# Padding the 24-row operands of two bf16 matmuls to 128 partitions

## The chip, the core and the metric

The kernel runs on one core of one Trainium2 chip. The metric is the device time of one execution in microseconds (us), here of the single core. Before the change three runs took 709.11, 709.21 and 713.2 us, a median of 709.21 us.

## What is computed

A block of four layers over x, eight sequences of 256 tokens with 128 channels (2048 tokens, all float32). Each layer adds its result to x, and each first normalizes x over the channels:

```
x = x + state_space(layernorm(x))      # gated linear recurrence
x = x + moe(layernorm(x))              # 8 experts, top 2, plus a shared one
x = x + attention(layernorm(x))        # 16 heads of 8 channels
x = x + moe(layernorm(x))              # the same weights again

# moe, per token:
scores = softmax(x @ w_router.T); w, idx = top_k(scores, 2); w = w / (w.sum() + 1e-20)
cw     = (one_hot(idx, 8) * w[..., None]).sum()          # 8 routing weights, 2 of them not zero
y      = sum_e cw[e] * (silu(x @ wg[e]) * (x @ wu[e])) @ wd[e]     # 176 hidden columns each
y      = y + (silu(x @ wg_s) * (x @ wu_s)) @ wd_s
```

The change concerns the two moe layers alone, and in them how `cw` reaches the hidden activations.

## The kernel before

**Tiling.** The tokens are cut into 4 chunks of 512 columns (`CHUNKS`, `CHUNK`). In a moe layer the hidden columns of all nine experts stand side by side, 9 x 176, cut into 13 blocks of 128 (`KT = 13`). The first 11 blocks (`ROUTED = 11`) hold only routed experts. Channels or hidden columns lie on the 128 partitions and tokens run along the free dimension.

**One step.** A moe layer, `feed_forward`, is 4 chunks of 13 steps. Every float32 product of a step is split in three fp32r matmuls (`split3`, lines 191 to 193): high times high, low times high, high times low. Step k of chunk c is, on TensorE:

1. `gate(k)`: three matmuls into bank k % 2 (block 12 into bank 4). It waits for the silu of step k - 2, which frees the bank.
2. `up(k)`: three matmuls into bank 2 + k % 2 (block 12 into bank 5). It waits for `h` of step k - 2, VectorE's reading of that bank.
3. `spread_weights(k)`, line 1233, for k below 11: one bf16 matmul. It multiplies `SEL`, a 0/1 matrix that says which expert a hidden column belongs to, with `CWT`, the routing weights with tokens along the free dimension, and so repeats each token's weight on the 128 partitions of the block.
4. `down(k - 3)`: three matmuls that add to the output in bank 6. It waits for the low part of the hidden block (`lo`).

The routing weight is kept to float32 precision as three bf16 parts, so the contraction of the spread is 3 x 8 = 24 rows. The other engines follow: ScalarE takes the silu of the gate (line 1023); VectorE multiplies it with the spread weight (line 776), then with `up` (line 781, which signals `h`); ScalarE rounds that product to fp32r (line 1009); GpSimd computes the rest (line 379, `lo`).

**Routing of the next chunk.** It is worked in between the steps: VectorE normalizes chunk c + 1 after step 0, TensorE turns it after step 1 (line 1182) and computes the router's logits after step 4 (line 1188). ScalarE takes the exponential after the silu of step 5 and the cast behind it (line 995). VectorE finds the largest scores after step 6 (`largest_scores`, lines 728 to 732) and the experts after step 7 (`best_experts`, lines 738 to 746). GpSimd makes the masked weights after steps 8 to 10 and writes the three bf16 parts to `cwb` (lines 365 to 372). TensorE turns `cwb` by four bf16 transposes at the end of step 12 (`turn_weights`, line 1197), and ScalarE copies the turned weights from PSUM to `CWT` (line 999).

**Order.** Every engine runs a program that is written out by hand, and semaphores tie them together; nothing is reordered by a scheduler. In the first chunk steps 0 to 3 are arranged differently: the spreads of blocks 0 and 1 stand next to each other. In the last chunk of the first moe layer the first pieces of attention (statistics, Newton steps, normalization, `turn` on line 1114) are worked in between the steps too.

**Loading.** SyncE's queue loads all inputs at the start, `select` (the float32 source of `SEL`, 24 rows of 1408) behind the feed-forward weights and ahead of `expert_no` and the attention weights. VectorE waits for all six feed-forward loads together before line 552, and casts `select` to `SEL` on line 569.

Of the kernel before, what the change touches and what calls it, by code (L numbers as in the profile page):

```python
# [19 lines left out]
BF16 = mybir.dt.bfloat16  # L20
# [5 lines left out]
P = 128  # L26
B, T = 8, 256
TILES = B * T // P
CHUNK = 512
CT = CHUNK // P  # L30
CHUNKS = B * T // CHUNK
TB = T // P
HEADS, HD = 16, 8
E, TOPK, FF = 8, 2, 176
KT = math.ceil((E + 1) * FF / P)
ROUTED = E * FF // P
# [36 lines left out]
def build(nc, x, w_in_out, w_ssm, w_ssm_out, ssm_cols, log_gamma, w_router, w_gate, w_up, w_down,  # L73
          w_qkv, w_pre, w_post, w_attn_out, b_attn_out, rope, ident, select, expert_no, out):
    with ExitStack() as ctx:
        def sb(name, shape, dt=F32):
            return ctx.enter_context(nc.sbuf_tensor(name, shape, dt))
# [11 lines left out]
        F = [sb(f"F{n}", [P, B * T]) for n in range(6)]  # L89
# [17 lines left out]
        WGH, WGL = sb("WGH", [P, KT * P], F32R), sb("WGL", [P, KT * P], F32R)  # L107
        WUH, WUL = sb("WUH", [P, KT * P], F32R), sb("WUL", [P, KT * P], F32R)
        WDH, WDL = sb("WDH", [P, KT * P], F32R), sb("WDL", [P, KT * P], F32R)
        SEL = sb("SEL", [3 * E, ROUTED * P], BF16)  # L110
        EXN = sb("EXN", [P, E])

        early = sb("early", [P, 1])
# [12 lines left out]
        topi = sb("topi", [P, CT, 8], U32)  # L126
        topf = sb("topf", [P, CT, 2])
        rc = [sb(f"rc{n}", [P, CT]) for n in range(5)]
        cwb = sb("cwb", [P, CT, 3, E], BF16)
        CWT = sb("CWT", [3 * E, CHUNKS * CHUNK], BF16)  # L130

        SG = [F[4][:, n * CHUNK:(n + 1) * CHUNK] for n in range(3)]
        HF = [F[5][:, n * CHUNK:(n + 1) * CHUNK] for n in range(4)]
# [11 lines left out]

        RP = [[F[n][:, m * CHUNK:(m + 1) * CHUNK] for m in range(4)] for n in (6, 9)]
        V = F[2][:, :].rearrange("p (t n) -> p t n", n=P)
        SELF = F[5][0:3 * E, 0:ROUTED * P]
        VH, VL = ([sb(f"{name}{n}", [P, TB * P], F32R) for n in range(2)] for name in ("VH", "VL"))
        OT = F[3]  # L150
        QP = [F[7][:, n * T:(n + 1) * T] for n in range(RING)]
# [8 lines left out]
        bank = [PS[:, n * CHUNK:(n + 1) * CHUNK] for n in range(8)]  # L160
# [65 lines left out]


        LOGITS = bank[7][:, 0:CT * E].rearrange("p (t e) -> p t e", e=E)
        TURNED_WEIGHTS = bank[7][0:3 * E, 0:CHUNK // 2].bitcast(BF16)

        def trace_bank(i):

# [45 lines left out]
        def _(sp):  # L278
# [12 lines left out]
                         w_down.rearrange("(k p) n -> p k n", p=P)).then_inc(in_ffn, 16)  # L291
            sp.dma_start(SELF, select).then_inc(in_ffn, 16)
            sp.dma_start(EXN[:, :], expert_no).then_inc(in_ffn, 16)
# [16 lines left out]
        @block.gpsimd  # L310
        def _(pool):
            nc.gpsimd.memset(idle[:, :], 0.0)
            nc.gpsimd.memset(ones[:, :], 1.0).then_inc(ones_ready, 1)
            pool.wait_ge(ones_ready, 1)

# [129 lines left out]
        def _(dve):  # L445
# [118 lines left out]
            for h in range(HALVES):  # L564
# [3 lines left out]
                                        ALU.max).then_inc(SA["delta"], 1)  # L568
            nc.vector.tensor_copy(SEL[:, :], SELF).then_inc(w_hi, 1)
            dve.wait_ge(w_hi, 5)  # L570
# [342 lines left out]
        def _(act):  # L913
# [68 lines left out]
            def feed_forward(f, then=None):  # L982
# [14 lines left out]
                def turned_weights(c):  # L997
                    act.wait_ge(R["cwt"], c + 1)
                    nc.scalar.copy(CWT[:, bass.ts(c, CHUNK)], TURNED_WEIGHTS).then_inc(R["cwT"], 1)

# [108 lines left out]
        def _(pe):  # L1109
# [64 lines left out]
            def feed_forward(f, then=None, before=None):  # L1174
# [17 lines left out]
                def turn_weights(c, with_result):  # L1192
# [3 lines left out]
                    for t in range(CT):  # L1196
                        last = nc.tensor.transpose(TURNED_WEIGHTS[:, t * P:(t + 1) * P], cwb[:, t, :, :], IDB[:, :])
                    last.then_inc(R["cwt"], 1)
# [29 lines left out]
                def spread_weights(c, k):  # L1228

                    if k < ROUTED:  # L1230
                        if k == 0:
                            pe.wait_ge(R["cwT"], c + 1)
                        nc.tensor.matmul(bank[4 + k % 2][:, :], SEL[:, k * P:(k + 1) * P], CWT[:, bass.ts(c, CHUNK)],  # L1233
                                         start=True, stop=True).then_inc(G["cw"], 1)
# [174 lines left out]
def rope_tables():  # L1409

    half = HD // 2
    freq = (np.float32(1.0) / np.float32(10000.0) ** (np.arange(half, dtype=np.float32) / np.float32(half))).astype(np.float32)
    ang = np.arange(T, dtype=np.float32)[:, None] * freq[None, :]
    cos, sin = np.cos(ang).astype(np.float32).T, np.sin(ang).astype(np.float32).T
    cos = np.tile(np.concatenate([cos, cos]), (HEADS, 1))
    sin = np.tile(np.concatenate([-sin, sin]), (HEADS, 1))
    s = np.float32(HD ** -0.5)
    return np.ascontiguousarray(np.concatenate([cos * s, sin * s, cos, sin], axis=1))


def laid_out(L0_attn_a_u, L0_attn_a_W_in, L0_attn_a_W_out, L0_attn_a_Wp, L0_attn_a_bp, L0_attn_a_alpha_log,
             L0_attn_a_delta_bias, L0_attn_a_log_gamma, L0_attn_b_w_qkv, L0_attn_b_w_pre, L0_attn_b_w_post,
             L0_attn_b_w_out, L0_attn_b_b_out, L0_ffn_w_router, L0_ffn_wg, L0_ffn_wu, L0_ffn_wd, L0_ffn_wg_s,
             L0_ffn_wu_s, L0_ffn_wd_s):

    def side_by_side(routed, shared):
        w = np.concatenate([np.transpose(routed, (1, 0, 2)).reshape(P, E * FF), shared], axis=1)
        return np.pad(w, ((0, 0), (0, KT * P - w.shape[1])))

    swap = np.arange(P).reshape(HEADS, 2, HD // 2)[:, ::-1].reshape(P)  # L1430
    q, k, v = (L0_attn_b_w_qkv[:, n * P:(n + 1) * P] for n in range(3))
    down = np.concatenate([L0_ffn_wd.reshape(E * FF, P), L0_ffn_wd_s], axis=0)
    select = np.zeros((3, E, ROUTED * P), np.float32)
    for e in range(E):
        select[:, e, e * FF:(e + 1) * FF] = 1
    named = dict(
        x=L0_attn_a_u.reshape(B * T, P),
        w_in_out=np.stack([L0_attn_a_W_in, L0_attn_a_W_out]),
        w_ssm=np.concatenate([L0_attn_a_Wp.T, L0_attn_a_W_in.T], axis=1),
        w_ssm_out=L0_attn_a_W_out.T,  # L1440
        ssm_cols=np.stack([*L0_attn_a_bp.reshape(3, P), L0_attn_a_alpha_log, L0_attn_a_delta_bias], axis=1),
        log_gamma=np.repeat(L0_attn_a_log_gamma.reshape(1, 1), P, axis=0),
        w_router=L0_ffn_w_router.T,
        w_gate=side_by_side(L0_ffn_wg, L0_ffn_wg_s),
        w_up=side_by_side(L0_ffn_wu, L0_ffn_wu_s),
        w_down=np.pad(down, ((0, KT * P - down.shape[0]), (0, 0))),
        w_qkv=np.concatenate([q, q[:, swap], k, k[:, swap], v], axis=1),
        w_pre=np.repeat(L0_attn_b_w_pre.T, HD, axis=0),
        w_post=np.repeat(L0_attn_b_w_post, HD, axis=0),
        w_attn_out=L0_attn_b_w_out.T,  # L1450
        b_attn_out=L0_attn_b_b_out.reshape(P, 1),
        rope=rope_tables(),
        ident=np.eye(P, dtype=np.float32),
        select=select.reshape(3 * E, ROUTED * P),
        expert_no=np.tile(np.arange(E, dtype=np.float32), (P, 1)),
    )
    return {k: np.ascontiguousarray(v) for k, v in named.items()}


def program(nc, arrays):  # L1460
    args = {k: nc.dram_tensor(k, v.shape, mybir.dt.from_np(v.dtype), kind="ExternalInput").ap() for k, v in arrays.items()}
    out = nc.dram_tensor("out", (B * T, P), F32, kind="ExternalOutput").ap()
    build(nc, out=out, **args)
# [11 lines left out]
```

## Time and profile before

| | us |
|---|---|
| median of three runs | 709.21 |
| span of the profiled execution, first to last instruction | 706.8 |
| TensorE busy in it | 626.1 |
| VectorE busy | 553.6 |
| ScalarE busy | 451.8 |
| GpSimd busy | 361.1 |
| the two moe layers, about 116 to 265 us and 556 to 706.8 us | 149 and 151 |
| attention's heads, about 285 to 545 us | 260 |

PE is TensorE's matmuls, PEld its weight loads, DVE is VectorE, ACT ScalarE, POOL GpSimd, SP SyncE. A matmul's duration in the trace runs from its start to its modelled end, so successive matmuls overlap: the pace is read from the distance between their starts. "24\*128" behind a matmul is the rows and columns of the array that it uses. "issue" as the cause of idle time means that the profile shows nothing that the engine waited for.

### The profile page before, as it was taken

The numbers are of one execution on the slowest core, as the hardware profiler recorded it, in microseconds if no ns is written. First come the engines' busy times: TensorE is split into PE (matmuls) and PEld (weight loads), VectorE is DVE, ScalarE is ACT, GpSimd is POOL, SyncE is SP. The second block draws the span as 40 slices with busy tenths as digits, with TensorE's granted clock in tenths as the row PEclk, the third lists the DMA queues.
The fourth block names the chain that finished last, engine by engine and source line by source line (L and its number), as shares of the span: only waits on it lengthen the run. The fifth ranks groups of instructions, "written<-read, shape, count | busy, mean of one in ns | idle before, by whom it ended". The sixth has DMA issues, their size and how long they took to land.

```text
span 706.8 us, 12674 instructions
## 1 busy us (share of the span) xinstructions
PE 626.1 (89%) x3282; PEld 501.6 (71%) x3282; DVE 553.6 (78%) x1359; ACT 451.8 (64%) x1101; POOL 361.1 (51%) x478
## 2 busy tenths in 40 slices
PE   2643637999999998899999999999999799999997
PEld 2432535566666666799999999999998566666664
DVE  5979898765757979799999989999887876575653
ACT  2353602646464443799999999999997364646443
POOL 0455261464646545766555656566552146464643
PEclk9965555999999999999999999999999799999999
DMA  8000000000000000000000000000000000000001
GB/s 259 7 0 0 1 0 30 2 0 1 0 0 1 0 1 0 1 0 1 0 0 0 0 0 0 0 0 0 0 1 1 0 1 0 1 16 0 15 1 30
DMA packets 6818, 6.60 MB, mean 9 GB/s; under 512 B 1260, under 2 KB 5612, under 8 KB 6788
## 3 DMA queue, kind: packets, MB, share of 16 engines
q1 hardware_dynamic: 6788, 6.26, 3.0%
q8 instruction: 12, 0.20, 0.1%
q14 instruction: 18, 0.15, 0.1%
HBM read 5.21 MB, written 1.05 MB: 9 GB/s over the span
## 4 chain that ended last, share of the span: by engine, by line
PE 77%; DVE 16%; issue 3%; POOL 1%; ACT 1%; DMA 1%; POOLq 0%; SPq 0%; DVEq 0%; ACTq 0%
PE PS L191 17%; PE PS L1353 15%; PE PS L193 14%; PE PS L192 14%; PE PS L1373 8%; PE PS L1233 4%; DVE DIAG L503 1%; PE PS L1188 1%; DVE stats L455 1%; DVE FW L485 1%; DMA X<-x 1%; PE PS L1128 1%; DVE WDH L552 1%; DVE FW L597 1%; DVE F L614 1%
## 5 line engine op out<-in xcount | busy, mean ns | idle before, releaser
L379 POOL TENSOR_TENSOR HL<-F,HH 128x512 fp32r<-128x512 f32 x104 | 134.1, 1290 | 118.7 <-ACT HH L1009 118.7
L1353 PE MATMUL PS<-F,FW 128*128 (+1 forms) x512 | 131.3, 380 | 0.1
L433 POOL TENSOR_TENSOR F<-F,rz 128x256 f32<-128x256 f32 x128 | 78.7, 615 | 102.2 <-DVE rz L876 101.6
L1086 ACT ACTIVATE F<-PS,nmax 128x256 f32<-128x256 f32 x256 | 120.5, 484 | 3.0 <-DVE nmax L885 3.0
L1023 ACT ACTIVATE F<-PS 128x512 f32<-128x512 f32 x104 | 62.2, 598 | 88.6 <-PE PS L193 81.3
L776 DVE TENSOR_TENSOR F<-F,PS 128x512 f32<-128x512 f32 x88 | 60.4, 687 | 66.9 <-PE PS L1233 51.0
L880 DVE TENSOR_TENSOR HL<-PS,HH 128x512 fp32r<-128x512 f32 x128 | 88.5, 691 | 22.7 <-ACT HH L1081 21.2
L191 PE MATMUL PS<-HH,VH 128*128 128x256 f32 x256 | 96.1, 375 | 0.2 <-DVE HL L880 0.2
L1353 PEld LDWEIGHTS PS<-F,FW 128*128 128x128 f32 x512 | 87.6, 190 | 7.1 <-issue 0.3
L781 DVE TENSOR_TENSOR F<-F,PS 128x512 f32<-128x512 f32 x104 | 71.5, 687 | 20.5 <-PE PS L193 14.1
L885 DVE TENSOR_REDUCE nmax<-PS 128x2 f32<-128x512 f32 x128 | 87.1, 681 | 0.1
L1081 ACT CAST HH<-PS 128x512 fp32r<-128x512 f32 x128 | 75.3, 588 | 11.5 <-PE PS L1373 1.1
L427 POOL TENSOR_TENSOR FW<-F,WPRE 128x256 f32 (+1 forms) x128 | 78.4, 613 | 3.0 <-issue 1.0
L1373 PE MATMUL PS<-ID,F 128*128 128x128 f32 x512 | 76.7, 272 | 2.4 <-POOL F L433 1.7
L1009 ACT CAST HH<-F 128x512 fp32r<-128x512 f32 x104 | 63.8, 613 | 17.6 <-DVE F L781 16.7
L192 PE MATMUL PS<-HL,VH 128*128 128x256 f32 x256 | 71.9, 281 | 0.0
L193 PE MATMUL PS<-HH,VL 128*128 128x256 f32 x256 | 71.8, 280 | 0.0
L1092 ACT ACTIVATE F<-F,rz 128x256 f32<-128x256 f32 x128 | 66.4, 519 | 0.0
L891 DVE SCALAR_TENSOR_TENSOR F<-PS,WPOST,F 128x256 f32 (+1 forms) x128 | 61.5, 480 | 0.4 <-PE PS L193 0.4
L1373 PEld LDWEIGHTS PS<-ID,F 128*128 128x128 f32 x512 | 59.2, 140 | 3.2 <-POOL F L433 3.2
L1086 ACT ACTIVATION_READ_ACCUMULATOR F<-PS,nmax 128x1 f32 x256 | 54.1, 211 | 0.0
L191 PEld LDWEIGHTS PS<-HH,VH 128*128 128x128 f32 x256 | 48.3, 189 | 4.9 <-DVE HL L880 1.7
(204 smaller groups left out, 1301.7 us busy)
## 6 DMA issues: line engine op xcount, KB each, us to landing
out<-X SPq DMA_DIRECT2D x4, 256.0 KB, 2.3
FW<-w_gate SPq DMA_DIRECT2D x1, 832.0 KB
FW<-w_up SPq DMA_DIRECT2D x1, 832.0 KB
FW<-w_down SPq DMA_DIRECT2D x1, 832.0 KB
FW<-rope SPq DMA_DIRECT2D x1, 512.0 KB, 3.3
WQ<-w_qkv SPq DMA_DIRECT2D x1, 320.0 KB, 6.5
WS<-w_ssm SPq DMA_DIRECT2D x1, 256.0 KB, 6.0
F<-select SPq DMA_DIRECT2D x1, 132.0 KB
```

The source lines that it names most:

```text
L191: nc.tensor.matmul(out_ap, wh, mh, start=start, stop=False)
L192: nc.tensor.matmul(out_ap, wh, ml, start=False, stop=False)
L193: return nc.tensor.matmul(out_ap, wl, mh, start=False, stop=stop)
L379: nc.gpsimd.tensor_tensor(HL[slot(k, 4)][:, :], HF[slot(k, 3)][:, :], HH[slot(k, 4)][:, :].bitcast(F32), ALU.subtract).then_inc(G["lo"], 1)
L427: nc.gpsimd.tensor_tensor(QP[k][:, :], QT[:, bass.ts(x // HEADS, T)], WPRE[:, bass.ds(x % HEADS, 1)].broadcast_to([P, T]), ALU.mult).then_ ...
L433: nc.gpsimd.tensor_tensor(PN[k][:, T:2 * T], PN[k][:, T:2 * T], rz[k][:, 1:2].broadcast_to([P, T]), ALU.mult).then_inc(SH["pn"], 1)
L880: nc.vector.tensor_tensor(PTL[k][:, :], bank[2 + k % 2][:, :], PTH[k][:, :].bitcast(F32), ALU.subtract).then_inc(SH["lo"], 1)
L885: nc.vector.tensor_reduce(nmax[k][:, :], score_bank(k)[:, :].rearrange("p (i j) -> p i j", j=T), AX.X, ALU.max, negate=True).then_inc(SH[" ...
L1081: nc.scalar.copy(PTH[k][:, :], bank[2 + k % 2][:, :]).then_inc(SH["hi"], 1)
L1086: last = nc.scalar.activation(PN[k][:, i * T:(i + 1) * T], score_bank(k)[:, i * T:(i + 1) * T], ACT.Exp, bias=nmax[k][:, i:i + 1], accum_o ...
L1353: last = nc.tensor.matmul(score_bank(k)[:, i * T:(i + 1) * T], QP[k][:, i * P:(i + 1) * P], KF[:, bass.ts(x // HEADS, T)], start=True, sto ...
L1373: last = nc.tensor.transpose(bank[2 + k % 2][:, j * T + i * P:j * T + (i + 1) * P], PN[k][:, i * T + j * P:i * T + (j + 1) * P], ID[:, :])
```

## The change

The two operands of the spread and the operand of the transposes are made 128 rows (partitions) or columns instead of 24, and the new part is zero. The host pads the array `select` with zero rows. `cwb` is laid out with 16 x 8 = 128 columns for each block of tokens, of which the program still writes the first 24; GpSimd clears the whole of it once at the start. The turned weights, their copy to `CWT`, and `SEL` then have 128 partitions. All other instructions and all waits stay.

```diff
-        SEL = sb("SEL", [3 * E, ROUTED * P], BF16)
+        SEL = sb("SEL", [P, ROUTED * P], BF16)
...
-        cwb = sb("cwb", [P, CT, 3, E], BF16)
-        CWT = sb("CWT", [3 * E, CHUNKS * CHUNK], BF16)
+        cwb = sb("cwb", [P, CT, P // E, E], BF16)
+        CWT = sb("CWT", [P, CHUNKS * CHUNK], BF16)
...
-        SELF = F[5][0:3 * E, 0:ROUTED * P]
+        SELF = F[5][:, 0:ROUTED * P]
...
-        TURNED_WEIGHTS = bank[7][0:3 * E, 0:CHUNK // 2].bitcast(BF16)
+        TURNED_WEIGHTS = bank[7][:, 0:CHUNK // 2].bitcast(BF16)
...
             nc.gpsimd.memset(idle[:, :], 0.0)
+            nc.gpsimd.memset(cwb[:, :, :, :], 0.0)
             nc.gpsimd.memset(ones[:, :], 1.0).then_inc(ones_ready, 1)
...
-    select = np.zeros((3, E, ROUTED * P), np.float32)
+    select = np.zeros((P // E, E, ROUTED * P), np.float32)
     for e in range(E):
-        select[:, e, e * FF:(e + 1) * FF] = 1
+        select[:3, e, e * FF:(e + 1) * FF] = 1
...
-        select=select.reshape(3 * E, ROUTED * P),
+        select=select.reshape(P, ROUTED * P),
```

On TensorE, within a step of the first chunk, the rows before the change are these (the last matmul of `up`, the spread, the three of `down`, the first of the next `gate`; the shape is that of the moving operand):

```order
L193 MATMUL PS<-XH,WUL 128x512
L1233 MATMUL PS<-CWT,SEL 24x512
L191 MATMUL PS<-HH,WDH 128x512
L192 MATMUL PS<-HL,WDH 128x512
L193 MATMUL PS<-HH,WDL 128x512
L191 MATMUL PS<-XH,WGH 128x512
```

After the change the same place reads:

```order
L193 MATMUL PS<-XH,WUL 128x512
L1234 MATMUL PS<-CWT,SEL 128x512
L191 MATMUL PS<-HH,WDH 128x512
L192 MATMUL PS<-HL,WDH 128x512
L193 MATMUL PS<-HH,WDL 128x512
L191 MATMUL PS<-XH,WGH 128x512
```

Nothing has moved; only the spread's rows went from 24 to 128. On GpSimd the start of the program reads after the change:

```order
L312 MEMSET idle 128x3
L313 MEMSET cwb 128x512
L314 MEMSET ones 128x128
L318 ISA
L318 TENSOR_TENSOR WSL<-WS,WSH 128x512
```

Of these the second row is new, and `ones` comes behind it.

## Rows read from the trace of the kernel before

**Rows 1.** The page: the span, and the ending chain by line.
```profile
span 706.8 us, 12674 instructions
PE PS L191 17%; PE PS L1353 15%; PE PS L193 14%; PE PS L192 14%; PE PS L1373 8%; PE PS L1233 4%; DVE DIAG L503 1%; PE PS L1188 1%; DVE stats L455 1%; DVE FW L485 1%; DMA X<-x 1%; PE PS L1128 1%; DVE WDH L552 1%; DVE FW L597 1%; DVE F L614 1%
```

**Rows 2.** One chunk: its us, then PE, PEld, DVE, ACT, POOL busy, granted clock, DMA.
```profile
168.60:203.70 35.10, 35.10 (x152) 23.96 (x150) 22.50 (x56) 19.63 (x33) 18.95 (x25) 1.00 0.00 0
```

**Rows 3.** Line 1233 alone: matmuls (ns min/median/max), idle us and times before it.
```profile
L1233 PE MATMUL PS<-CWT,SEL x88: 374/385/385, 126.0 to 693.2; 24*128 24x512 bf16 x44, 24*128 x44
  issue: 30.3, 84
```

**Rows 4.** Timeline of TensorE's matmuls: start us, duration us, line, tiles.
```profile
173.12 0.40 PE L193 MATMUL PS<-XH,WUL 128*128 x1
173.45 0.39 PE L1233 MATMUL PS<-CWT,SEL 24*128 x1
173.76 0.51 PE L191 MATMUL PS<-HH,WDH 128*128 128x512 f32 x1
174.10 0.40 PE L192 MATMUL PS<-HL,WDH 128*128 128x512 f32 x1
174.34 0.40 PE L193 MATMUL PS<-HH,WDL 128*128 128x512 f32 x1
```

**Rows 5.** Timeline of TensorE's weight loads in the same step [idle before].
```profile
173.44 0.09 PEld L1233 LDWEIGHTS PS<-CWT,SEL 24*128 24x128 bf16 x1 [0.36 <-issue]
...
174.34 0.59 PEld L1252 LDWEIGHTS PS<-ID,FW 128*128 128x128 f32 x4
```

**Rows 6.** Matmul timeline: `up(10)` of that chunk, then two adjoining spreads of chunk 0.
```profile
183.51 0.39 PE L191 MATMUL PS<-XH,WUH 128*128 x1
...
183.97 0.40 PE L193 MATMUL PS<-XH,WUL 128*128 x1
...
126.00 0.60 PE L1233 MATMUL PS<-CWT,SEL 24*128 24x512 bf16 x2
126.53 0.66 PE L1182 MATMUL PS<-ID,FW 128*128 128x128 f32 x4
```

**Rows 7.** Matmul timeline: last matmul ahead of line 1197, second one behind.
```profile
189.32 0.40 PE L193 MATMUL PS<-HH,WDL 128*128 128x512 f32 x1
...
190.31 0.39 PE L192 MATMUL PS<-XL,WGH 128*128 x1
```

**Rows 8.** ScalarE's timeline: the silu of step 5.
```profile
170.26 0.60 ACT L1023 ACTIVATE F<-PS 128x512 f32<-128x512 f32 x1 [2.40 <-PE PS L193]
```

**Rows 9.** VectorE's timeline: first product of step 6, last product of step 8.
```profile
174.93 0.69 DVE L776 TENSOR_TENSOR F<-F,PS 128x512 f32<-128x512 f32 x1 [2.25 <-ACT F L1023]
...
182.38 0.69 DVE L781 TENSOR_TENSOR F<-F,PS 128x512 f32<-128x512 f32 x1
```

**Rows 10.** Start of chunk 0 on TensorE: `up(2)` after its wait.
```profile
127.96 0.50 PE L191 MATMUL PS<-XH,WUH 128*128 128x512 f32 x1 [0.77 <-DVE F L781]
```

**Rows 11.** Last chunk of the first moe layer: spread 2, normalization for attention, its turn.
```profile
231.79 0.39 PE L1233 MATMUL PS<-CWT,SEL 24*128 24x512 bf16 x1
241.75 1.11 DVE L485 TENSOR_SCALAR FW<-X,mv,rs 128x128 f32<-128x128 f32 x4
243.32 0.60 PE L1114 MATMUL PS<-ID,FW 128*128 128x128 f32 x4
```

**Rows 12.** The start: clearing `ones`, TensorE's first matmul, VectorE's line 552.
```profile
0.78 0.20 POOL L313 MEMSET ones<- 128x128 f32 x1
3.79 1.23 PE L1119 MATMUL PS<-WN 128*128 128x128 f32 x4 [3.79 <-DMA lg<-log_gamma]
26.11 1.02 DVE L552 CAST WGH<-FW 128x1664 fp32r<-128x1664 f32 x1
```

**Rows 13.** Two stretches of the start; the last two columns: DMA share, GB/s.
```profile
14.00:18.00 4.00, 1.67 (x7) 1.08 (x5) 2.77 (x17) 0.00 (x0) 0.00 (x0) 1.00 1.13 258
19.00:20.00 1.00, 0.20 (x1) 0.20 (x2) 1.00 (x5) 0.00 (x0) 0.00 (x0) 1.00 0.03 8
```

## The prediction, made before the changed kernel was timed

> **What bounds the kernel now.** I read the page first, then the busy time by stretch, then the chain of work that ended last, and then the timelines of single steps. The span is 706.8 us, and the median of the runs, 709.21 us, stands 2.4 us above it; I take the same 2.4 us for after. The ending chain is mostly TensorE's, and line 1233, the spread, has 4% of it [rows 1]. Within the moe layers TensorE is the bound outright: one chunk takes 35.1 us and TensorE is busy for all of it, while VectorE has 22.5, ScalarE 19.6 and GpSimd 19.0 us of work, at the full granted clock, 1.00 [rows 2].
>
> Next, what a spread costs on TensorE. The distance between starts is the pace. Between the first and third matmul of `up(10)` it is 0.46 us for two, so 0.23 us a matmul [rows 6]. Around a spread, from the last matmul of `up` to the second of `down`, it is 174.10 - 173.12 = 0.98 us for three [rows 4]. The spread itself is not slow: two of them next to each other take 0.53 us up to the next matmul, of which the second has the 0.31 us that a spread has elsewhere (173.76 - 173.45), so the first takes 0.22 us [rows 4, 6]. Three matmuls without a disturbance would take 0.23 + 0.22 + 0.23 = 0.68 us. So **each spread costs a toll of 0.30 us** beside its own slot.
>
> The weight loads show where it is. The spread's load begins at 173.44, together with its matmul, after 0.36 us in which the load path waited for nothing that the profile shows ("issue"). The load for line 1252, whose tiles are 128\*128 like those of its neighbours, begins at 174.34, exactly when the matmul ahead of it begins, and is hidden under it [rows 4, 5]. The idle time with cause "issue" stands before 84 of the 88 spreads [rows 3]. Both edges pay: 0.10 on entering (0.33 instead of 0.23), 0.09 on leaving (0.31 instead of 0.22), and 0.11 before the second matmul (0.34 instead of 0.23), 0.30 in all [rows 4]. I read this as a change of the array's shape from 128\*128 to 24\*128 and back, over which weights aren't loaded ahead.
>
> The Trainium skill, TensorEngine Tiling (Array Packing), section Key Properties, states this as a rule: changing the tiling mode drains the engine. The trace agrees as far as 0.30 us a spread goes. Another sentence of the skill speaks against the change: the table at the end of TensorE: Matmul & The Clock Gate (Why this matters for your kernels) has a matmul of 32 rows take as long as one of 128; by that alone the time would stay at 709.2 us, and this is the second rival below.
>
> **The change part by part.**
>
> 1. *The spreads.* All become 128\*128, like their neighbours. If the toll goes, 88 x 0.30 = 26.4 us less work on TensorE. The matmul's slot goes by its 512 columns, which stay.
>
> 2. *The turning of the weights*, eight groups of four transposes, 128\*24 now. From the last matmul ahead to the second behind the group takes 0.99 us [rows 7]. Without a toll, and with the four loads at 0.09 us each (the only bf16 load there is [rows 5]), it would be 0.23 + 0.36 + 0.23 = 0.82. The bounds are a gain of 0.30 (the toll of a spread) and, with loads of 0.15 us, a quarter of the 0.59 us of line 1252's four [rows 5], a loss of 0.07. I take a gain of 0.1, in six groups on the path: 0.5 us.
>
> 3. *Where other engines are late next.* `up(10)` waits for the last product of step 8, `h(8)`. In three chunks of each layer the routing of the next chunk lies ahead of it on ScalarE and VectorE. The silu of step 5 starts at 170.26; behind it come the exponential with two table loads, the silu of step 6, the scores and the experts; `h(8)` ends at 182.38 + 0.69 = 183.07 [rows 8, 9]. TensorE has no part in this stretch of 12.81 us, so it doesn't shrink: VectorE waits in it for ScalarE (2.25 us), not for a spread. `up(10)` starts at 183.51, 13.25 us after 170.26 [rows 6, 8]. Five spreads lie between (5 to 9), so TensorE would want it after 13.25 - 1.50 = 11.75 us. With 0.04 us for the signal it must wait 12.85 - 11.75 = 1.10 us. Six chunks: **6.6 us given back**. The wait begins as soon as the toll saved is over 0.08 us a spread (5 x 0.08 = 0.40, the slack of today).
>
> 4. *Chunk 0.* There `up(2)` already waits 0.77 us for VectorE [rows 10], which works through statistics and normalization, and the next `up` follows VectorE too. Three spreads of each layer (0 to 2) gain nothing: 6 x 0.30 = 1.8 us. The bounds are 0 and two times a few spreads more; the others of that chunk are TensorE's own.
>
> 5. *The last chunk of the first layer.* Between spread 2, at 231.79, and the turn for attention, at 243.32, VectorE works without a pause until its normalization ends at 242.86 [rows 11]. That is 11.07 us and the signal, 11.11; TensorE now needs 11.53, and 11.53 - 1.50 = 10.03 with five tolls less: 1.1 us given back.
>
> 6. *The clearing of `cwb`*, 512 bf16 columns. The nearest row is that of `ones`, 128 columns in 0.20 us; four times that is 0.8 us. `ones` is then there at about 1.8 us, and TensorE's first matmul isn't before 3.79 [rows 12]. Hidden; uncovered it would be 0.2 to 0.8 us.
>
> 7. *The load of `select`* grows from 24 to 128 rows of 5.6 KB, 0.57 MB more. The queues move 258 GB/s up to about 18 us and are all but empty from 19 on [rows 13], so they end 2.2 us later, at about 21 us. VectorE's first cast of the feed-forward weights begins at 26.11 [rows 12]. Hidden with 5 us to spare; uncovered it is at most 2.2 us.
>
> 8. *The cast to `SEL` and ScalarE's copy of the turned weights* have as many elements per partition as before. More partitions cost nothing in any pair of rows that I have; I take zero.
>
> Sum: 26.4 + 0.5 - 6.6 - 1.8 - 1.1 = 17.4 us. Span 706.8 - 17.4 = 689.4, median **691.8 us**, 2.5% less.
>
> **The rivals.**
>
> *The toll is only partly the shape's.* In this trace the only bf16 matmuls are also the only ones that aren't 128\*128; a change of type between fp32r and bf16 may have its share. If half of it stays, 88 x 0.15 = 13.2 us are to be had, the wait at `up(10)` is 5 x 0.15 - 0.40 = 0.35 us (six times, 2.1), chunk 0 keeps 0.9 and attention's turn 0.3: about 10 us, 699 us.
>
> *Nothing changes.* The toll is wholly that of the type, and the padding doesn't do its work: 709 us. For it speaks the same mixing of two causes. Against it: weights of float32 transposes are loaded ahead among fp32r matmuls [rows 5], so TensorE does go from one kind of number to another without a toll, though not to a two-byte one.
>
> *The full gain.* The waits of 3 and 5 don't come, because something in ScalarE's and VectorE's stretch shortens as well: 709.2 - 26.9 = 682.3. Against it stands that the stretch waits for no matmul.
>
> *Slower.* The toll stays, and the load that it exposes grows with the rows: 0.09 us now for the bf16 load [rows 5], 0.15 if it came to that of the 128-row loads of line 1252 (a quarter of 0.59 us). 88 x 0.06 + 32 x 0.06 = 7.2 us, 716.4 us. From 0.06 us a load on it is over 1% slower. Against it: it needs both that the shape has no part in the toll and that rows cost time in a load.
>
> **How the numbers follow.** Chances: the forecast 0.70 (687 to 697, by the bounds of parts 2 to 5), half a toll 0.10, nothing 0.13, the full gain 0.04, slower 0.03. A difference of about 1%, 7 us, is what a measurement of this kernel can tell from no change. Faster by more than that: 0.70 + 0.04 + 0.07 of the half case = 0.81; within 1%: 0.13 + 0.03 = 0.16; slower: 0.03. The range from 684 to 703 us takes in the forecast and the half case and leaves out less than 0.2.
>
> **What would show it.** Right: the loads of line 1234 begin under the matmul ahead, and the idle time with cause "issue" before them is gone; last `up` to second `down` takes 0.68 us instead of 0.98; a middle chunk takes about 33 us instead of 35.1 (11 x 0.30 less, 1.1 back); there is a new idle time of about 1.1 us before `up(10)`, ended by VectorE's line 781. Wrong: distances of 0.98 us as before (type, not shape); distances of 0.68 without the waits (part 3 misread), or with more of them at other steps; a weight load of line 1234 longer than 0.09 us.

## The result, and the profile after

The changed kernel takes 690.13 us, the median of four runs (689.34 to 690.64), against 709.55 us of the kernel before, measured with it: a ratio of 0.9728 with a 95% interval of 0.9705 to 0.975. The forecast was 691.8 us in a range from 684 to 703. In the profiled executions the span, from the first to the last instruction, is 687.5 us instead of 706.8 [rows 1], 19.3 us less.

From the page of the changed kernel: the span, the busy time of the engines, the chain that ended last, by engine and by line (all lines from 313 on stand one line later than before).

```profile
span 687.5 us, 12655 instructions
PE 598.7 (87%) x3262; PEld 497.8 (72%) x3282; DVE 552.4 (80%) x1359; ACT 452.6 (66%) x1101; POOL 361.8 (53%) x479
...
PE 66%; DVE 23%; issue 5%; ACT 3%; DMA 1%; POOL 1%; POOLq 0%; SPq 0%; DVEq 0%; ACTq 0%
PE PS L1354 16%; PE PS L191 13%; PE PS L193 12%; PE PS L192 12%; PE PS L1374 8%; DVE F L777 2%; DVE F L782 1%; PE PS L1234 1%; DVE DIAG L504 1%; PE PS L1189 1%; DVE FW L486 1%; DVE stats L456 1%; DMA X<-x 1%; DVE topi L739 1%; DVE nt L480 1%
```

The spread, 4% of the chain before [rows 1], is down to 1%, and VectorE's two products (lines 777 and 782), which weren't among the large shares, are now on the chain. Around a spread the starts of TensorE's matmuls stand like this (timeline of the matmuls: start, duration, line, tiles):

```profile
160.53 0.40 PE L193 MATMUL PS<-XH,WUL 128*128 x1
160.77 0.39 PE L1234 MATMUL PS<-CWT,SEL 128*128 x1
160.81 0.58 PE L191 MATMUL PS<-HH,WDH 128*128 128x512 f32 x1
161.23 0.39 PE L192 MATMUL PS<-HL,WDH 128*128 128x512 f32 x1
```

From the last matmul of `up` to the second of `down` it is 161.23 - 160.53 = 0.70 us, where it was 0.98 [rows 4]. The toll of a spread was 0.28 us, and it is gone. It is gone at all of them: where the place between `up` and `down` is undisturbed (82 of the 88 spreads), the distance is 0.985 us in the mean before and 0.698 after, 0.287 less. (This profile has the weight loads of all 88 spreads but the matmuls of only 68; around the 20 that weren't recorded the distance is 0.70 us too.) The weight loads of the same place:

```profile
160.77 0.10 PEld L1234 LDWEIGHTS PS<-CWT,SEL 128*128 128x128 bf16 x1 [0.27 <-issue]
160.78 0.20 PEld L191 LDWEIGHTS PS<-HH,WDH 128*128 128x128 f32 x1
161.00 0.19 PEld L192 LDWEIGHTS PS<-HL,WDH 128*128 128x128 f32 x1
```

The load of line 1234 still begins with its matmul, after 0.27 us of idle time with cause "issue" (0.36 before [rows 5]). What has changed is what comes behind: the next load begins at once, 0.01 us later.

The new wait is at `up(10)`. TensorE's, VectorE's and ScalarE's timelines of one chunk (in brackets the idle time before, and what ended it):

```profile
177.37 0.39 PE L193 MATMUL PS<-XH,WGL 128*128 x1
178.66 0.50 PE L191 MATMUL PS<-XH,WUH 128*128 x1 [0.90 <-DVE F L782]
179.00 0.39 PE L192 MATMUL PS<-XL,WUH 128*128 x1
```
```profile
177.92 0.69 DVE L782 TENSOR_TENSOR F<-F,PS 128x512 f32<-128x512 f32 x1
```
```profile
165.80 0.60 ACT L1024 ACTIVATE F<-PS 128x512 f32<-128x512 f32 x1 [2.11 <-PE PS L193]
```

The silu of step 5 starts at 165.80 and `h(8)` ends at 177.92 + 0.69 = 178.61, 12.81 us later, which is exactly the length it had before [rows 8, 9]. `up(10)` starts 0.05 us behind it. TensorE could have started at 177.37 + 0.23 = 177.60, so it starts 1.06 us late (of which the profile shows 0.90 as idle, since a matmul's end is modelled), and the first load after the wait isn't hidden (0.34 us to the next matmul instead of 0.23): 1.17 us in all. The six waits show 0.96, 0.90, 0.83, 0.96, 0.84 and 0.83 us of idle time, so six of them cost 7.0 us.

Busy time by stretch, from logits to logits, for the same two chunks of the first layer; the columns are those of [rows 2]. Before:

```profile
133.88:168.46 34.58, 34.58 (x145) 23.53 (x144) 21.80 (x55) 19.74 (x33) 19.16 (x25) 1.00 0.00 1
168.46:203.52 35.06, 35.06 (x150) 23.92 (x149) 22.45 (x55) 19.63 (x33) 18.91 (x25) 1.00 0.00 0
```

After:

```profile
131.53:164.01 32.48, 31.52 (x143) 23.51 (x144) 21.70 (x55) 19.91 (x34) 19.15 (x25) 1.00 0.00 1
164.01:196.87 32.86, 31.96 (x146) 23.90 (x148) 22.31 (x56) 19.77 (x33) 18.90 (x25) 1.00 0.00 1
```

A chunk is 2.1 to 2.2 us shorter, and TensorE, busy throughout before, now stands still for 0.9 to 1.0 us in each.

### The profile page after: what moved, and what is told of

Same layout as the page of the kernel before. It is cut to its first block, busy times and chain, and to the rows that moved or that the text cites. A ratio compares the mean times of both kernels' runs of the same rounds, so it can differ in the third digit from the quotient of the medians.

```text
span 687.5 us, 12655 instructions
## 1 busy us (share of the span) xinstructions
PE 598.7 (87%) x3262; PEld 497.8 (72%) x3282; DVE 552.4 (80%) x1359; ACT 452.6 (66%) x1101; POOL 361.8 (53%) x479
## 4 chain that ended last, share of the span: by engine, by line
PE 66%; DVE 23%; issue 5%; ACT 3%; DMA 1%; POOL 1%; POOLq 0%; SPq 0%; DVEq 0%; ACTq 0%
PE PS L1354 16%; PE PS L191 13%; PE PS L193 12%; PE PS L192 12%; PE PS L1374 8%; DVE F L777 2%; DVE F L782 1%; PE PS L1234 1%; DVE DIAG L504 1%; PE PS L1189 1%; DVE FW L486 1%; DVE stats L456 1%; DMA X<-x 1%; DVE topi L739 1%; DVE nt L480 1%
## 5 line engine op out<-in xcount | busy, mean ns | idle before, releaser
L191 PE MATMUL PS<-HH,WDH 128*128 128x512 f32 x104 | 56.8, 547 | 1.5 <-POOL HL L380 1.5
```

What stands on the lines that cost most here:

```text
L191: nc.tensor.matmul(out_ap, wh, mh, start=start, stop=False)
```

## Where the 19.3 us of the profile are

A moe layer is measured here from VectorE's first reading of the logits (line 720 before, 721 after) to its last residual (line 766 or 767), from start to start. The kernels of the other rows are described under the experiments.

| kernel | first layer, us | second layer, us | both |
|---|---|---|---|
| before | 146.8 | 145.3 | 292.1 |
| changed | 138.9 | 136.2 | 275.1 |
| changed, second profile | 139.0 | 136.3 | 275.3 |
| spread_only | 139.5 | 136.7 | 276.2 |
| turn_only | 146.1 | 144.6 | 290.7 |
| rows64 | 146.1 | 144.6 | 290.7 |
| rows96 | 139.0 | 136.3 | 275.4 |
| f32r_24rows | 154.2 | 149.6 | 303.8 |
| f32r_128rows | 139.0 | 136.3 | 275.3 |
| no_exp | 135.4 | 132.8 | 268.3 |
| split | 135.4 | 132.8 | 268.2 |
| split_before | 146.8 | 145.3 | 292.1 |

So 17.0 us of the 19.3 are in the two layers. The other 2.3 are outside them: 1.6 ahead of the first layer, 0.7 between the two. The part ahead is in the rows of VectorE's first reading of the logits; before, changed, and the changed kernel's second profile:

```profile
117.94 0.19 DVE L720 TENSOR_REDUCE rc<-PS 128x4 f32<-128x32 f32 x1 [0.91 <-PE PS L1188]
```
```profile
116.31 0.19 DVE L721 TENSOR_REDUCE rc<-PS 128x4 f32<-128x32 f32 x1 [0.91 <-PE PS L1189]
```
```profile
117.18 0.19 DVE L721 TENSOR_REDUCE rc<-PS 128x4 f32<-128x32 f32 x1 [0.91 <-PE PS L1189]
```

Of the 1.6 us, 0.5 is there when VectorE's wait for `x` ends (line 455 begins at 8.82 us before and, as line 456, at 8.30 after), and the rest is gained between 39 and 45 us. The granted clock from 34 to 44 us was 0.68 before and 0.83 in this profile of the changed kernel; in its second profile it was 0.66, and there this stretch gained only 0.2 us. Before, then changed:

```profile
34.00:44.00 10.00, 5.94 (x16) 4.61 (x16) 6.72 (x5) 5.61 (x7) 6.00 (x2) 0.68 0.00 0
```
```profile
34.00:44.00 10.00, 5.64 (x20) 4.07 (x18) 7.05 (x9) 7.08 (x8) 5.51 (x2) 0.83 0.00 0
```

## The experiments

**The two halves of the change.** First the padding of the spread alone. Against the changed kernel `cwb`, its transposes and the copy of the turned weights go back to 24 columns or rows, while `SEL` and `CWT` keep 128:

```diff
-        cwb = sb("cwb", [P, CT, P // E, E], BF16)
+        cwb = sb("cwb", [P, CT, 3, E], BF16)
...
-        TURNED_WEIGHTS = bank[7][:, 0:CHUNK // 2].bitcast(BF16)
+        TURNED_WEIGHTS = bank[7][0:3 * E, 0:CHUNK // 2].bitcast(BF16)
...
-            nc.gpsimd.memset(cwb[:, :, :, :], 0.0)
+            nc.gpsimd.memset(CWT[:, :], 0.0)
...
-                    nc.scalar.copy(CWT[:, bass.ts(c, CHUNK)], TURNED_WEIGHTS).then_inc(R["cwT"], 1)
+                    nc.scalar.copy(CWT[0:3 * E, bass.ts(c, CHUNK)], TURNED_WEIGHTS).then_inc(R["cwT"], 1)
```

> The change in its one half: SEL and CWT have 128 rows and the spread is 128*128, while cwb, its transposes and the copy of the turned weights keep 24 (CWT's other rows are cleared once at the start). My theory, that the toll belongs to the change of the array's shape around each matmul: all 88 spreads are rid of it (0.70 us from the last matmul of up to the second of down, as in the changed kernel), and only the eight groups of transposes keep theirs, 0.99 us instead of 0.76, of which six are on the path: 690.1 + 1.4 = 691.5 us. Rival, that the padding of the turning carries a good part of the gain: 695 us or more.

Measured: 693.22 us, ratio 0.9779 (0.9746 to 0.9812); four runs between 691.70 and 694.35, so the median is 1.7 us over the expected 691.5 and the profiled run is on it. The layers take 1.1 us more than in the changed kernel (1.4 was expected), and the distances around a spread are as there, 0.70 us. The padding of the spread carries nearly all of the gain: 15.9 of the 17.0 us in the layers.

Then the padding of the turning alone. `cwb` and `CWT` are padded as in the changed kernel, `SEL` is not, and the spread reads 24 rows; its line against that of the changed kernel:

```diff
-                        nc.tensor.matmul(bank[4 + k % 2][:, :], SEL[:, k * P:(k + 1) * P], CWT[:, bass.ts(c, CHUNK)],
+                        nc.tensor.matmul(bank[4 + k % 2][:, :], SEL[:, k * P:(k + 1) * P], CWT[0:3 * E, bass.ts(c, CHUNK)],
```

> The other half: cwb, its transposes and the copy have 128 columns or partitions, while the spread still reads 24 rows of SEL and CWT. Theory (shape): the spreads keep 0.98 us, the groups of transposes take 0.76 instead of 0.99, six of them on the path: 709.5 - 1.4 = 708 us. Rival, the turning carries a good part: 704 us or less. It also tells whether the 1.6 us that the changed kernel's profile is early before the first moe layer hangs on the select load (24 rows here, so no gain there if it does).

Measured: 707.28 us against 708.84, ratio 0.9975 (0.9954 to 0.9995), where 708 us was expected. In the layers it is 292.1 - 290.7 = 1.4 us, as expected to the tenth. The first logits come at 116.97 us here, 1.0 us earlier than before although `select` still has 24 rows: at least that much of the time ahead of the first layer doesn't hang on that load.

**Shape or type.** In the kernel before, the only bf16 matmuls were also the only ones that aren't 128\*128. Two kernels take the type away and leave the shape as it was, before or after. The first is the kernel before with both operands of the spread in fp32r:

```diff
-        SEL = sb("SEL", [3 * E, ROUTED * P], BF16)
+        SEL = sb("SEL", [3 * E, ROUTED * P], F32R)
...
-        CWT = sb("CWT", [3 * E, CHUNKS * CHUNK], BF16)
+        CWT = sb("CWT", [3 * E, CHUNKS * CHUNK], F32R)
```

> The kernel before with SEL and CWT in fp32r instead of bf16 (the same values), still 24 rows: between the spread and its neighbours only the shape changes, not the type. Theory (shape): the toll stays, 0.98 us for the three distances, 709.5 us. Rival (type): the toll goes although the rows stay 24, 0.70 us, about 690 us. If the two share it, the distances lie between.

Measured: 719.85 us, ratio 1.014 (1.0096 to 1.0184): slower than either theory had it (709.5 or 690 us). The timeline of the matmuls, and that of the weight loads:

```profile
159.25 0.39 PE L193 MATMUL PS<-XH,WUL 128*128 x1
159.57 0.50 PE L1233 MATMUL PS<-CWT,SEL 24*128 x1
160.00 0.50 PE L191 MATMUL PS<-HH,WDH 128*128 128x512 f32 x1
160.34 0.40 PE L192 MATMUL PS<-HL,WDH 128*128 128x512 f32 x1
```
```profile
159.57 0.18 PEld L1233 LDWEIGHTS PS<-CWT,SEL 24*128 24x128 f32 x1 [0.36 <-issue]
159.99 0.19 PEld L191 LDWEIGHTS PS<-HH,WDH 128*128 128x128 f32 x1 [0.24 <-issue]
```

The three distances make 160.34 - 159.25 = 1.09 us. The toll is there with no change of type at all, so the type isn't its cause. It is even longer: over all undisturbed spreads the distance is 1.089 us, and 0.987 before (medians), 0.10 more. The whole of it lies between the starts of the spread and of the next matmul (0.43 us instead of 0.31), and the spread's own load, which begins only with its matmul, takes 0.18 us in fp32r and 0.09 in bf16 [rows 5]. That fits, though no run separates it from other causes. 88 x 0.102 = 9.0 us; the layers took 11.7 us more. The other 2.7 us are in chunk 0 of the first layer: from the first to the second logits it took 20.28 us instead of 16.94, 3.3 us more, where five spreads explain 0.5. There the granted clock fell for some us (0.50, the level of 1.2 GHz, from 129 to 133 us; in the kernel before it was 1.00 over the same stretch). What made it fall isn't tested:

```profile
129.00:133.00 4.00, 4.00 (x9) 2.44 (x8) 3.12 (x5) 1.93 (x4) 2.66 (x3) 0.50 0.01 4
```

The other kernel is the changed one with the same two tiles in fp32r, 128 rows:

```diff
-        SEL = sb("SEL", [P, ROUTED * P], BF16)
+        SEL = sb("SEL", [P, ROUTED * P], F32R)
...
-        CWT = sb("CWT", [P, CHUNKS * CHUNK], BF16)
+        CWT = sb("CWT", [P, CHUNKS * CHUNK], F32R)
```

> The changed kernel with SEL and CWT in fp32r instead of bf16: neither shape nor type changes around the spread. Theory (shape): nothing is left to win, 0.69 to 0.70 us for the three distances, 690 us, within 1 us of the changed kernel; the weight load may now begin under the matmul ahead of it, which in the changed kernel it doesn't (0.27 us of idle time with cause issue remains there). Rival (type has a share left): the distances fall under 0.68 us and the time under 688 us.

Measured: 690.84 us, ratio 0.9737 (0.9708 to 0.9766), the same as the changed kernel within the intervals. Matmuls, then loads:

```profile
159.38 0.39 PE L193 MATMUL PS<-XH,WUL 128*128 x1
...
159.84 0.40 PE L191 MATMUL PS<-HH,WDH 128*128 128x512 f32 x1
160.08 0.40 PE L192 MATMUL PS<-HL,WDH 128*128 128x512 f32 x1
```
```profile
159.38 0.19 PEld L1234 LDWEIGHTS PS<-CWT,SEL 128*128 128x128 f32 x1
159.61 0.19 PEld L191 LDWEIGHTS PS<-HH,WDH 128*128 128x128 f32 x1
```

160.08 - 159.38 = 0.70 us, the same sum. Here the load does begin under the matmul ahead of it, with no idle time. So the 0.27 us of "issue" that the bf16 load shows in the changed kernel belongs to the change of type, and costs nothing.

**How many rows are enough.** In the changed kernel the spread reads only the first 64, or the first 96 rows, which hold all that isn't zero. With 64:

```diff
-                        nc.tensor.matmul(bank[4 + k % 2][:, :], SEL[:, k * P:(k + 1) * P], CWT[:, bass.ts(c, CHUNK)],
+                        nc.tensor.matmul(bank[4 + k % 2][:, :], SEL[0:64, k * P:(k + 1) * P], CWT[0:64, bass.ts(c, CHUNK)],
```

> The changed kernel, with the spread reading only the first 64 rows of SEL and CWT (which hold all that isn't zero); all else, the padded turning too, as changed. Theory (any change of the array's shape costs the toll): the spread runs in 64 rows, 0.98 us for the three distances again, 707 us like the run that padded only the turning. Rival, the toll goes by the rows that are missing: 64 of 128 rows missing instead of 104 would leave 0.62 of it, 0.87 us and about 700 us.

> The same with the first 96 rows. Theory: the shape of the array is what counts, and if it has none of 96 rows, the matmul runs as 128*128 and there is no toll: 0.70 us, 690 us. Rival, anything under 128 rows pays, by rows missing (0.31 of the toll, 0.78 us, 696 us) or in full (707 us).

Measured: 706.45 us with 64 rows, ratio 0.9955 (0.994 to 0.997), and 691.67 us with 96, ratio 0.975 (0.9723 to 0.9776), the latter from two runs only. Expected were 707 and 690 us by the theory. The layers with 64 rows take the 290.7 us of the kernel that pads only the turning, with 96 those of the changed one. First 64 rows, then 96:

```profile
157.67 0.40 PE L193 MATMUL PS<-XH,WUL 128*128 x1
158.00 0.39 PE L1234 MATMUL PS<-CWT,SEL 64*128 x1
158.32 0.50 PE L191 MATMUL PS<-HH,WDH 128*128 128x512 f32 x1
158.65 0.39 PE L192 MATMUL PS<-HL,WDH 128*128 128x512 f32 x1
```
```profile
158.22 0.39 PE L193 MATMUL PS<-XH,WUL 128*128 x1
158.45 0.39 PE L1234 MATMUL PS<-CWT,SEL 96*128 x1
158.49 0.58 PE L191 MATMUL PS<-HH,WDH 128*128 128x512 f32 x1
158.91 0.40 PE L192 MATMUL PS<-HL,WDH 128*128 128x512 f32 x1
```

0.98 us with 64 rows and 0.69 with 96. The toll doesn't grow with the rows that are missing: it is there in full at 24 and 64 rows and not at all at 96 and 128. The Trainium skill (TensorEngine Tiling (Array Packing), Tiling Modes) lists row tilings of 32, 64 and 128 rows and none of 96, and under Key Properties says that a change of mode drains TensorE; all four row counts agree with that. What TensorE does in the 0.28 us of going to the smaller shape and back, a drain or something else, the traces don't show; and of the counts between 64 and 128 only 96 was run.

**The wait at `up(10)`.** First its supposed cause is taken out: the exponential of the routing becomes a copy, so this kernel leaves out the softmax's exponential, and its result isn't the block's.

```diff
-                    nc.scalar.activation(ex[:, :, :], z[:, :, :], ACT.Exp).then_inc(R["exp"], 1)
+                    nc.scalar.copy(ex[:, :, :], z[:, :, :]).then_inc(R["exp"], 1)
```

> The changed kernel with a copy in the place of the exponential in the routing (so its softmax is left out), and with it go ScalarE's two table loads of 1.28 us in each chunk. Theory (up(10) waits for VectorE, which is late from ScalarE's and its own work for the next chunk's routing): the last product of step 8 comes some 2.5 us earlier, the six waits of 1.24 us at up(10) go, 690.1 - 7.4 = 682.7 us. Rival (the wait has another cause, in VectorE's order or GpSimd's): 690 us.

Measured: 683.34 us, ratio 0.9645 (0.9621 to 0.9668). The layers are 6.8 us shorter than in the changed kernel, against 6 x 1.17 = 7.0 us of waits, and TensorE no longer waits for VectorE's line 782 at any `up(10)`. Its row in the same chunk has no idle time before it:

```profile
176.73 0.39 PE L191 MATMUL PS<-XH,WUH 128*128 x1
```

Then the same without leaving anything out. The second part of the routing's work on VectorE after step 7 (both comparisons and the reciprocal of the sum, now `mark_experts`) is moved behind the product that `up(10)` waits for, and GpSimd's masking, which reads it, one step later:

```diff
+                def mark_experts():
+
...
                         if k == 7 and not last:
                             best_experts()
+                        if k == 8 and not last:
+                            mark_experts()
...
-                        if k == 8 and not last:
+                        if k == 9 and not last:
                             weights_masked(R, c + 1, False)
-                        if k == 9 and not last:
                             weights_high()
```

> The changed kernel with the second half of best_experts (two comparisons and three small operations on VectorE, 1.9 us of its time with the wait of the comparisons for the shared port) moved from after step 7 to after step 8, and GpSimd's masking of the weights from after step 8 to after step 9, beside the next piece. The result is the same. Theory: the last product of step 8 is 1.9 us earlier, up(10) doesn't wait, nothing else becomes late: 690.1 - 7.4 = 682.7 us. Rival: the wait moves to a later step, since VectorE's or GpSimd's work is only shifted (the turning of the weights at step 12 waits for cwb, or down(8) for its low part): 686 us or more.

Measured: 682.95 us (682.79 to 683.81), ratio 0.9631 (0.9615 to 0.9647), faster than both kernels of the case. A chunk, from logits to logits, is 31.70 us, and TensorE is busy for all of it again:

```profile
163.00:194.70 31.70, 31.70 (x147) 23.98 (x149) 21.16 (x56) 19.86 (x33) 18.90 (x25) 1.00 0.00 0
```

The two comparisons are the larger part of what was moved, and most of their time isn't their own. In the kernel before, the pair took 0.29 us in chunk 0, where GpSimd was idle, and 1.37 us in the next chunks, where it ran a 1.29 us operation over the same stretch. VectorE's rows of chunk 0 and of a later chunk, GpSimd's row, and last VectorE's row of split, where the pair stands elsewhere and meets no operation of GpSimd's:

```profile
121.14 0.29 DVE L742 TENSOR_TENSOR rt<-EXN,topf 128x32 f32<-128x32 f32 x2
179.78 1.37 DVE L742 TENSOR_TENSOR rt<-EXN,topf 128x32 f32<-128x32 f32 x2
```
```profile
179.72 1.29 POOL L379 TENSOR_TENSOR HL<-F,HH 128x512 fp32r<-128x512 f32 x1 [1.33 <-ACT HH L1009]
```
```profile
175.83 0.29 DVE L745 TENSOR_TENSOR rt<-EXN,topf 128x32 f32<-128x32 f32 x2
```

In split the pair takes 0.29 us in every chunk, and VectorE is busy for 545.8 us instead of 552.4. So the move has two effects: it takes work out of the way of the product, and it ends a collision of 1.08 us in each of six chunks. In no_exp the collision hasn't gone but moved, to a small operation two rows on: in the same chunk line 746 takes 1.27 us there instead of 0.17, over a GpSimd operation of 1.30 us.

**The same move without the padding, and a second look at the changed kernel.** The first kernel is the one before with the edit of split.

> The kernel before, 24 rows, with the same move of the second half of best_experts as in split. Theory (the wait at up(10) is there only once the tolls are gone; before it there were 0.40 us of slack): nothing to win, 708.5 to 709.5 us. The padding on top of it is then worth 709 - 683 = 26 us instead of 19. Rival: the move has a value of its own, whatever the tolls: 702 us.

Measured: 709.96 us against 708.76, ratio 1.0005 (0.9989 to 1.0021). The layers take the same 292.1 us to the tenth. With 24 rows there was no wait to remove, although VectorE's busy time fell here too (547.5 us after 553.6). The padding is thus worth 18 to 19 us of the kernel's time as it was (17.0 in the layers), and 292.1 - 268.2 = 23.9 us in the layers once the routing's work stands elsewhere.

> The changed kernel once more, as the reference for the next run and to see how far the stretches outside the two moe layers differ between two profiles of the same kernel: 690 us. Of the 19.3 us that the first profile of it is shorter, 17.0 lie in the moe layers and 2.3 outside (1.6 ahead of the first one, 0.7 in attention). Theory: the 2.3 us are variation from run to run, and a second profile shows another number there; rival: they belong to the change (the larger select load, the clearing) and come again.

Measured: 690.46 us, ratio 0.9748 (0.9719 to 0.9778). The layers took 275.3 us, 0.2 more than in the first profile. Ahead of the first layer it was 0.8 us earlier than before instead of 1.6. Between the layers this profile again has the shorter 292.7 us (293.4 before), but split_before, with 24 rows, has 295.8 and rows96, with padding, 296.1. Over the profiles of all kernels the first logits come 116.2 to 117.9 us after the start, and the stretch between the layers takes 292.7 to 296.1 us. Kernels with and without padding overlap in both, so these stretches don't go with the padding as far as this can tell; of the part ahead, the two profiles of the changed kernel differ by 0.9 us among themselves.

## Why the prediction was right, and where its numbers were off

The time was 690.1 us for a forecast of 691.8, and the mechanism held: the toll went with the shape, and about a quarter of it came back as the wait at `up(10)`. For the layers alone the sum said 17.4 us and the profile 17.0. Several terms were off in size, and two of the signs misled.

1. *The spreads.* Foreseen was a toll of 0.30 us; it was 0.28 in the rows shown (0.98 to 0.70) and 0.287 in the mean of all, so 25.3 us and not 26.4. The 0.68 us for an undisturbed place was too small: its slot of 0.22 us came from a pair of adjoining spreads, while three distances without a spread take 0.69 us in this trace. The cause, the change of shape, was a reading of the trace before; f32r_24rows and rows64 show it now, and the two rivals on the type (half a toll, nothing) are out by f32r_24rows: no change of type, and the toll stays.
2. *The sign to look for* was wrong in part. I expected line 1234's loads to begin under the matmul ahead and the "issue" before them to go. It fell only from 0.36 to 0.27 us, and of 30.3 us in all 22.6 remain. f32r_128rows shows that this remainder goes with the type, and is harmless. The load also took 0.10 us instead of 0.09, which was named as a sign against the forecast and cost nothing. Had one judged by these rows alone, the change would have looked a failure; the distance between starts tells the truth.
3. *The turning.* 0.1 us a group was taken, in bounds from a gain of 0.30 to a loss of 0.07; it was 0.23, 1.4 us in the six groups. (Six times the 0.1 that was taken is 0.6, not the 0.5 of the sum.) The distance is 152.24 - 151.48 = 0.76 us after 0.99 [rows 7]. The timeline of the changed kernel:

```profile
151.48 0.40 PE L193 MATMUL PS<-HH,WDL 128*128 128x512 f32 x1
151.72 0.40 PE L1198 MATMUL PS<-IDB,cwb 128*128 128x128 bf16 x4
...
152.24 0.40 PE L192 MATMUL PS<-XL,WGH 128*128 x1
```

4. *The wait at `up(10)`.* The stretch of 12.81 us was the same to the hundredth, and `up(10)` came 12.86 us after the silu (12.85 was said). The wait is 1.17 us instead of 1.10: the smaller toll takes 0.06 off (five times 0.287 instead of 0.30), and the load that is laid open after a wait adds 0.11, which the sum had left out. That the wait comes from the routing's work, and only after the tolls are gone, is shown by no_exp, split and split_before.
5. *Chunk 0.* Between the first two readings of logits 16.94 us became 16.21, 0.73 us less; two spreads' tolls (3 and 4) are 0.57 us. The three that were to gain nothing gained next to nothing. `up(2)` still waits, 0.73 us after 0.77 [rows 10].
6. *The turn for attention.* 1.1 us was said. VectorE's normalization ends at 233.63 + 1.11 = 234.74 and the turn starts at 234.79, while TensorE was ready at 233.69 + 0.23 = 233.92: 0.87 us. VectorE's and TensorE's rows:

```profile
233.63 1.11 DVE L486 TENSOR_SCALAR FW<-X,mv,rs 128x128 f32<-128x128 f32 x4
```
```profile
233.69 0.40 PE L193 MATMUL PS<-HH,WDL 128*128 128x512 f32 x1
234.79 0.44 PE L1115 MATMUL PS<-ID,FW 128*128 128x128 f32 x2 [0.71 <-DVE FW L486]
```

7. *Clearing, load, cast, copy.* The clearing took 0.52 us (0.2 to 0.8 said) and is hidden. The queues still move 88 GB/s between 18 and 20 us and nothing after 20, so the load of `select` ends earlier than the 21 us that were said (its growth is 104 rows of 5.6 KB, 0.59 MB and not 0.57); VectorE's line 553 starts at 25.59 us without a wait. The cast to `SEL` took 1.59 us after 1.57, the copy of the turned weights 0.586 after 0.574: rows cost next to nothing there, as said.
8. *The rival with the full gain* left out its own part 4: with the 1.8 us of chunk 0 it is 684.1 us and not 682.3. It is out all the same, since the waits came.

With the measured sizes the sum is 25.3 + 1.4 - 7.0 - 1.7 - 0.9 = 17.1 us (six groups of 0.23, six waits of 1.17, six tolls of chunk 0), for the 17.0 of the layers; in single stretches it is off by up to 0.2 us, in chunk 0 for one. Against the forecast's 17.4 that is 1.1 less for the tolls, 0.4 less for the waits, 0.9 more for the turning and 0.3 more for the other two: terms that were too large and too small nearly cancelled, and that was luck. The time as a whole fell by 19.4 us where 17.4 was said. The difference doesn't come from the mechanism: 2.3 us of the profile's gain lie outside the layers, where nothing was foreseen, and the second profile has 1.4 us there.

## What to carry to other kernels

A small matmul between large ones can cost more by its shape than by its size. Where the rows or columns of an operand fall short of the array's and the engine is the bound, read the distance from the matmul ahead to the second one behind, and compare it with the same number of undisturbed ones; here padding with zero rows cost no matmul time (0.70 us for three distances, 0.69 without a spread). Before booking the gain, look which wait has less slack than what is gained up to it: here a slack of 0.40 us in five steps turned a quarter of the gain into waiting, and moving work that isn't urgent behind the product that TensorE needs gave it back.

## What the runs showed of the hardware

- The toll of a change of shape is there in full at 24 rows and at 64 (0.98 us for three distances) and absent at 96 (0.69) and 128 (0.70); here a matmul on 96 rows among such on 128 was free of it.
- A change between fp32r and bf16 costs no time at 128\*128 (0.70 us with and without it), although the profile then shows 0.27 us of idle time before the bf16 load. That idle time is no measure of what a load costs.
- A load of 128 columns took 0.09 us in bf16 and 0.18 us in fp32r at 24 rows, 0.10 and 0.19 at 128 rows: the type counts and the rows hardly do. Among 128\*128 matmuls the load costs nothing. Around a 24-row spread the fp32r kernel loses 0.10 us more than the bf16 one, about the difference of the two loads.
- Two small VectorE operations that took 0.29 us alone took 1.37 us where GpSimd ran a 1.29 us operation over the same stretch.
